# Attention on one core: one DMA instead of four for each slab of turned scores, and an exponential that reads its keys in another order

## The diff under test

The four DMAs that fill a slab (32 partitions of 4 KB each to 32 partitions) become one, which reads 32 partitions of 16 KB and writes 128 partitions of 4 KB. In that order partition `j` of the block, quarter `q`, lands on partition `4 j + q` of the slab. For the keys to come out in their old places, key `4 j + q` of a tile must stand where key `32 q + j` stood: the exponential reads the scores with a step of four elements and writes `probs` in order. The semaphores of the moves count 16 instead of 64 a slab.

```diff
-        MOVE_COUNT = 16 * BLOCKS
+        MOVE_COUNT = 16
...
+        def by_quarter(row):
+
+            return row.rearrange("p (m j q) -> p m q j", m=TILES, q=BLOCKS)
...
-                for q in (0, 2, 1, 3):
-                    sp.dma_start(pt_raw[q * BLOCK:(q + 1) * BLOCK, a, :],
-                                 turned[a * BLOCK:(a + 1) * BLOCK, buf, q].rearrange("p m t i -> p (m t i)"),
-                                 ).then_inc(moved[a], 16)
+                sp.dma_start(pt_raw[:, a, :], turned[a * BLOCK:(a + 1) * BLOCK, buf].rearrange("p q m t i -> p (q m t i)"),
+                             ).then_inc(moved[a], 16)
...
-                nc.scalar.activation(probs[:, j % PROBS, :], scores[j % 2][:, :], ACT.Exp, bias=neg_max[:, s:s + 1],
+                nc.scalar.activation(probs[:, j % PROBS, :].rearrange("p (m q j) -> p m q j", m=TILES, q=BLOCKS),
+                                     by_quarter(scores[j % 2]), ACT.Exp, bias=neg_max[:, s:s + 1],
                                      scale=1.0, accum_out=row_sum[:, s:s + 1]).then_inc(exp_ready, 1)
```

## What the kernel has to compute

```python
# x: (32, 128, 32, 32) f32; 1024 tokens a batch, 128 channels
mean, var = over (batch, H, W) for each channel
t = (x - mean) * rsqrt(var + 1e-5) * gamma + beta      # -> (B, 1024, C)
k_q_v = t @ W_kqv.T + b_kqv
q, k, v = split(k_q_v)
s = q @ k.T / sqrt(C)                                  # (B, 1024, 1024)
o = softmax(s) @ v @ W_proj.T + b_proj
out = o.transpose(0, 2, 1).reshape(x.shape) + x
```

## The kernel as it stood

| | |
|---|---|
| three runs | 921.76 us median (913.04 to 923.64) |
| the profiled execution | 914.44 us, its span 912.6 us |
| TensorE busy | 828.9 us, 91% |
| VectorE busy | 805.8 us, 88% |
| ScalarE busy | 692.3 us, 76% |
| GpSimd busy | 690.3 us, 76% |
| queue of the moves and of x | 54336 packets, 153.16 MB, 63.7% of 16 engines' span |
| chain of waits, by engine | PE 37%, DVE 16%, SyncE's queue 13%, DMA 11%, issue 11%, POOL 6% |

### One profiled run, no edit

The page is one execution under the profiler, slowest core; times in us unless marked ns, Lnnn a source line. Parts: engine busy times, 40 slices in busy tenths (PEclk is TensorE's granted clock), DMA queues, the critical chain, the costliest instruction groups (busy, mean ns, idle before and its releaser), DMA issues.

```text
span 912.6 us, 14716 instructions
## 1 busy us (share of the span) xinstructions
PE 828.9 (91%) x3789; PEld 675.1 (74%) x3789; DVE 805.8 (88%) x908; ACT 692.3 (76%) x1005; POOL 690.3 (76%) x325
## 2 busy tenths in 40 slices
PE   1057999999999999989999999999999999999986
PEld 1035888787788788878888888888788878787874
DVE  7979989998899899979999999998899999898981
ACT  1058888887888788878888888888788878887861
POOL 0005888888788898877888888887788878887884
PEclk9999999999999999999999999999999999999998
DMA  9927788888898888878888988889888888898784
GB/s 339 409 91 173 185 228 224 215 221 201 224 243 229 216 219 214 221 190 241 231 225 219 230 213 224 210 224 244 226 209 226 220 214 210 223 247 222 194 226 132
DMA packets 82683, 201.94 MB, mean 221 GB/s; under 512 B 28912, under 2 KB 29424, under 8 KB 82672
## 3 DMA queue, kind: packets, MB, share of 16 engines
q1 hardware_dynamic: 54336, 153.16, 63.7%
q10 hardware_dynamic: 28336, 48.64, 18.4%
HBM read 50.60 MB, written 16.91 MB: 74 GB/s over the span
## 4 chain that ended last, share of the span: by engine, by line
PE 37%; DVE 16%; SPq 13%; DMA 11%; issue 11%; POOL 6%; ACT 3%; ACTq 1%; DVEq 1%; POOLq 0%
PE value_sums L634 15%; SPq L192 13%; DMA pt_raw<-turned 10%; POOL pt_low L245 6%; PE scores L611 6%; PE scores L612 5%; PE scores L613 5%; DVE neg_max L484 5%; DVE turned L495 5%; DVE stats L442 2%; PE projected L596 2%; PE projected L589 2%; DVE value_sums L508 1%; ACT pt_high L340 1%; PE projected L590 1%
## 5 line engine op out<-in xcount | busy, mean ns | idle before, releaser
L245 POOL TENSOR_TENSOR pt_low<-pt_raw,pt_high 128x1024 fp32r<-128x1024 f32 x256 | 614.4, 2404 | 146.3 <-ACT pt_high L340 123.6
L495 DVE STREAM_TRANSPOSE turned<-probs 128x1024 f32<-128x1024 f32 x256 | 315.4, 1232 | 42.4 <-DMA pt_raw<-turned 41.2
L347 ACT ACTIVATE probs<-scores,neg_max 128x1024 f32<-128x1024 f32 x256 | 285.8, 1117 | 79.5 <-DVE neg_max L484 77.6
L340 ACT CAST pt_high<-pt_raw 128x1024 fp32r<-128x1024 f32 x256 | 267.7, 1046 | 79.3 <-DMA pt_raw<-turned 54.3
L484 DVE TENSOR_REDUCE neg_max<-scores 128x1 f32<-128x1024 f32 x256 | 308.4, 1205 | 19.9 <-PE scores L613 19.8
L611 PE MATMUL scores<-u_high,y_high 128*128 128x512 f32 x512 | 208.0, 406 | 17.3 <-DVE y_low L474 8.7
L612 PE MATMUL scores<-u_low,y_high 128*128 128x512 f32 x512 | 200.7, 392 | 0.0
L613 PE MATMUL scores<-u_high,y_low 128*128 128x512 f32 x512 | 200.3, 391 | 0.0
L634 PE MATMUL value_sums<-pt_high,v_high 128*128 128x512 f32 x512 | 140.0, 397 | 6.7 <-ACT pt_high L340 6.7
L634 PE MATMUL value_sums<-pt_high,v_low 128*128 128x512 f32 x512 | 137.1, 391 | 0.0
L634 PE MATMUL value_sums<-pt_low,v_high 128*128 128x512 f32 x512 | 136.5, 389 | 0.0
(11 more groups left out here) (61 smaller groups left out, 509.7 us busy)
## 6 DMA issues: line engine op xcount, KB each, us to landing
pt_raw<-turned SPq DMA_DIRECT2D x1024, 128.0 KB, 3.0
turned<-in_x SPq DMA_DIRECT2D x32, 512.0 KB, 8.8
inv_rows<-inverses ACTq DMA_DIRECT2D x64, 256.0 KB, 3.8
out_dram<-x_in ACTq DMA_DIRECT2D x32, 512.0 KB, 5.2
x_in<-in_x ACTq DMA_DIRECT2D x28, 512.0 KB, 4.7
x_in<-in_x SPq DMA_DIRECT2D x4, 512.0 KB, 6.9
inverses<-inv_sum ACTq DMA_DIRECT2D x64, 2.0 KB, 2.2
w_in<-in_w_kqv ACTq DMA_DIRECT2D x1, 192.0 KB, 4.2
```

Source lines behind the costliest of these rows:

```text
L245: nc.gpsimd.tensor_tensor(slab(pt_low[:, buf, a]), pt_raw[:, a, :], slab(pt_high[:, buf, a]).bitcast(F32), ALU.subtract).then_inc(pt_low_r ...
L340: nc.scalar.copy(pt_high[:, buf, a].rearrange("p m i -> p (m i)"), pt_raw[:, a, :]).then_inc(pt_high_ready, 1)
L347: nc.scalar.activation(probs[:, j % PROBS, :], scores[j % 2][:, :], ACT.Exp, bias=neg_max[:, s:s + 1], scale=1.0, accum_out=row_sum[:, s:s ...
L495: nc.vector.transpose(turned[:, buf, :, :, t, :].rearrange("p q m i -> p m q i"), probs[:, j % PROBS, :].rearrange("p (m q j) -> p m q j", ...
```

## Forecast, written ahead of the run

The prediction took TensorE to bound the loop; 921.8 - 8 (shorter waits) - 2 (tail) + 2 (exponential) gave about 913 us, leaned to 910 us because the profiled run took 914 us, with 896 to 928 us as the range.

## On the chip

The kernel now needs 15.7% more time.

The changed kernel takes 1063.62 us (median of four runs, 1061.92 to 1065.59), against 921.57 us for the kernel before (median of four, 913.04 to 923.64): a ratio of 1.157 with a 95% interval of 1.151 to 1.163. It is 142 us slower. The forecast was 910 us, with 928 us as the upper end of its range.

The account below looks back on a forecast made before the run.

Parts of the forecast that it names:

- the price of the new move: Filling a slab in the loop: one issue and one landing of four times the bytes should take 3.5 to 4.5 us.
- The price of the old move: SyncE's four issues a slab, about 2.4 us, then 3.0 us until the last has landed: 5.4 us in all.
- the gain: Shorter ScalarE and VectorE waits for moves: about 8 us reaches TensorE, and 1 to 2 us more in the tail.
- an engine with slack: ScalarE at 82% busy, 18% free: of at most 64 us added to its exponentials, perhaps 2 us reaches TensorE.
- The strongest way to slower: Exponential's strided read costs 500 ns or so more each, ScalarE holds up the scores, time near 945 us; slower by over 2%: 0.11.
- The permuted activation: Measure for the exponential's strided PSUM read: 805 against 687 ns in order, so 0 to 250 ns added to each of 256.
- The ceiling: TensorE idles 1 to 2.5% of the loop of about 820 us, so quicker transfers can save only 8 to 25 us.

## Looking back

### Why the prediction was wrong

**The step that failed** is the price of the new move. The prediction took it that one issue and one landing of four times the bytes would need 3.5 to 4.5 us for a slab of 512 KB, on the ground that the bytes are the same and three issues of 591 ns go. It needs 6.1 us by itself, where the four DMAs need 4.2 us, and 7.2 us in the kernel. The forecast counted bytes and issues and priced every 4 KB packet alike. Moves timed alone show that an engine is busy with 4 KB for an estimated 292 ns in the four DMAs and 450 ns in the one that reads 32 partitions of 16 KB and writes 128 partitions.

The price of the old move was too high as well. The prediction had 5.4 us, four issues and then a landing of 3.0 us, but a landing is counted from the start of its issue (alone, the new move landed after 6.1 us and took 6.1 us in all, its issue of 0.54 us included). So the fourth issue was in it twice: 3 x 0.59 + 3.0 is 4.8 us in the kernel. Even at the forecast's own 3.5 to 4.5 us the gain was smaller than it seemed. (Its sum, 921.8 - 8 - 2 + 2, is 913.8 and not about 913; nothing hangs on that.)

**The main cause** of the 142 us is this one DMA's layout, a row of 16 KB in one partition against four partitions on the other side, which makes the packets of the moves slow. With the key order and the exponential of the change, but four DMAs a slab, the kernel took 913.7 us. With one DMA of the same 512 KB that reads 128 partitions straight (which leaves out the regrouping) it took 880.3 us, against 1063.6 us. Between these two kernels only the source partitions of the move differ. Why the layout is slow inside the DMA engines was not isolated; what the runs show is that the same holds in the other direction (128 partitions to rows of 16 KB in 32, 6.3 us), not from 32 to 32 (4.2 us by four DMAs, 4.3 us by one in packets of 16 KB), and that it stays when the DMA is cut by rows (6.0 us) but mostly goes when it is cut by quarters (4.8 us).

**How it reached the end.** In three ways, of which the prediction had none.

1. ScalarE issues transfers of its own: the inverses, their spread and the output. They wait behind the slow packets, and an issue that follows another at once is held. The spread's issue went from 368 to 2794 ns and the store's from 374 to 1896 ns, 191 us more of ScalarE's time in all; alone, beside moves of this shape, such a second issue took 3610 ns, beside four DMAs a slab 466 ns. The prediction called ScalarE an engine with slack, by its 82% of busy time, and did not ask what its queue does.
2. ScalarE also waits in line for the store of the output to land before it reloads x. The store landed after 8.5 us, where it had been 5.2 us, and the casts behind it stood idle for 55.4 us, 28 times (some 10 us of it ScalarE's own issues of the reload); before the change the trace names none. On the chain of waits this landing is the largest entry, 18%.
3. The moves come too late by themselves. With all of ScalarE's transfers in the loop issued by SyncE, the changed kernel still took 1023.8 us; ScalarE then waited 167.8 us and VectorE 135.8 us for the moves, with DMA busy 0.91 of the loop. The same edit cost the kernel before next to nothing (926.6 against 923.6 us, with 36.0 and 26.4 us of those waits). How the 142 us divide between the three isn't settled: that edit removed the first two together, made SyncE wait 42.8 us for stores, and TensorE's granted clock, 0.95 in the changed kernel, was 0.99 with it.

**The forecast had the warning in a row.** DMA was busy 0.85 of the loop before the change. The prediction read this as a reason why little would be gained; it also meant that there was no room for 1.3 times the engine time on the queue of the moves. By the page's shares its packets went from 581 to 770 us, and both queues together from 749 to 910 us, which is nearly the whole old span of 912.6 us.

**The strongest way to slower was the wrong one.** It was a dearer exponential, 500 ns or so each. The exponential took 1117 ns before and 1116 ns after. The permuted activation that served as the measure (805 against 687 ns) differs from its neighbour in more than the order that it reads: it reads SBUF and has a scale by channel, while the other reads PSUM, as the exponential does.

**The ceiling was too low as well.** From TensorE's 97.56 and 99.16% of busy time the prediction allowed 8 to 25 us for everything that quicker moves could bring. With the quick straight move the kernel was 35 us faster than the kernel before on the same chip (880.3 against 915.5 us). The count of matmuls showed it better than the busy time: 453 and 462 in two stretches of 100 us before, 473 in the run with no idle TensorE, 2 to 4% more.

Two sections of the Trainium skill, page "DMA: Bandwidth & Descriptors", bear on this. "Issuing engines are not separate DMA queues" states that transfers of different issuing engines run on the same 16 DMA engines and interleave; the runs agree: ScalarE's 2 KB store landed after 8.4 us beside the changed moves and after 2.0 us beside the four DMAs a slab. It adds that the time on the sequencer to initiate a DMA is usually small relative to the DMA itself. For the spread of the inverses it was 368 ns of 3.8 us to landing before the change, but 2794 ns of 9.6 us after it, and there the measurement decides. The section "Bandwidth" has the rule to batch DMAs to 1 MiB and more, beside a table of loads from HBM into SBUF; by it four times the bytes in a DMA should help. The straight DMA of 512 KB agrees (2.9 us, where four of 128 KB took 4.2 us, though in another layout), the one of the change does not (6.1 us).

### What to carry to other kernels

Before joining DMAs, time the joined shape by itself: equal bytes in equally many packets took 770 us of engine time in one layout and, at 46.4% of a span of 878.4 us, 408 us in another, and where DMA is busy four fifths of the loop such a difference is more than the slack. Prefer a cut in which a row on one side meets one partition on the other: here such moves took 2.9 to 4.4 us, and those with a row of 16 KB against four partitions 6.0 to 6.3 us. Ask also who else issues transfers, and where: an engine with 18% free time that issues in line is held when its queue backs up (2794 ns an issue in place of 368), and the profile shows this as long DMA issues and as idle time with the releaser "issue", not as a wait for the moves.

### What the runs showed of the hardware

- A 512 KB move inside SBUF took 2.9 us from 128 partitions straight to 128, 4.3 us from 32 partitions of 16 KB to 32 (in packets of 16 KB, the others in packets of 4 KB), 6.1 us from 32 to 128, and 6.3 us from 128 to 32.
- ScalarE's exponential read PSUM with a step of four floats in 1116 ns, and in order in 1117 ns.
- A DMA issue of ScalarE took 0.33 us as the first behind slow moves and 3.6 us as the second. The hold is not ScalarE's alone: of three such moves in a row the third took SyncE 3.8 to 3.9 us to issue, the first two 0.54 to 0.61 us.
- Four DMAs to every fourth partition are slightly slower alone (4.4 against 4.2 us a slab), and yet the kernel with them was 1.4% faster (913.74 against 923.61 us). Its queue's packets took 59.3% of a span of 914.9 us, against 63.7% of 912.6 us; whether that is the reason isn't shown.
